# Attention layer with 16 heads: the last query tiles projected in a bank each, the last sums taken in halves, and a table load moved

## The chip, the cores and the metric

One core of one Trainium2 chip. The metric is the device time of one launch in microseconds (us); less is better. "The timed runs" are unprofiled executions; the profile is one further execution, recorded by the hardware profiler.

## What is computed

x is 4096 rows of 256 float32. The layer is

```
xn  = layernorm(x)
out = x + attention(xn) + ffn(xn)

attention: q, k, v = split(xn @ w_qkv); 16 heads of 16 columns
           softmax(q k^T / 4, causal) @ v, heads joined, @ w_out
ffn:       xn @ base_W^T + base_b + adapter(xn)
           adapter: one expert of 8, chosen once from the means of xn and xn^2;
           relu(xn @ down + bd) @ up + bu, @ conv^T + bc
```

## The kernel before

The program has two blocks. `layernorm_projections` walks over 8 chunks of 512 rows: VectorE (DVE) takes mean and variance, ScalarE (ACT) the square root of the variance (`root`, L658), DVE normalises (L732), TensorE (PE) transposes, ACT copies the transposed chunk and sums its squares (L663, L666), and PE projects it to q, k and v. q and k are written to memory as two float16 parts each and loaded back in another layout. Ahead of chunk 0 the weights of q and k get a scale: ACT squares them (L652), PE adds the squares up over the partitions (L825), DVE and ACT take the norm (L745, L671). ACT's queue holds, in this order: six weight loads, the squares (L652), `root(0)` (L658), the norm, and then the transposed chunk. A table of coefficients must be in place on ACT for each function; the compiler puts the loads in (ACT_TABLE_LOAD).

`attention` works on 32 items: 8 query chunks of 512 rows by 4 groups of 4 heads (`ORDER`; chunk 0 comes last, so items 28 to 31 are the causal triangle alone). An item has a step for each 128 keys, 576 steps in all, steps 572 to 575 in the last item. The pieces of work are:

- maxima: a first pass of scores (L990) whose row maxima DVE takes (L1155), a number of "units" that run ahead;
- scores of a step, two pairs of heads, in three PSUM banks of `s2` (L1015), then `exp` on ACT (L1089) into one of five slots of `probs`, and for the diagonal steps a causal cut on GpSimd (POOL), `select` (L1126);
- weighing: the step's probabilities times v, added up in the bank `acc` (L1048), in one or two pieces of columns; each piece is four matmuls, which the trace shows as eight records;
- at an item's end DVE transposes `acc` to `o_t` (`take_acc`, L1193) and takes reciprocals of the sums (L1197), POOL multiplies (`normalise`, L1118), and after every second item (a pair) DVE transposes the result to `on` (`put_back`, L1204);
- every second pair has both halves of a query chunk's heads, and is projected with w_out: `project` (L1005), four tiles of 128 rows, two matmuls a tile (four records): `on` of the first pair and of this one. The tile goes to one of two places in `s1` in turn, so that tile t waits until DVE has added tile t-2 to the feed-forward rows (`add_projection`, L1162). SyncE (SP) stores each tile (L928).

All queues are written out ahead by a planner, `Plan.run`, which follows PE, ACT, DVE and POOL with fixed costs (`Weights`) and picks the next piece for PE: a weighing goes in when it is due, when more than five steps are behind, or when it makes neither the next score nor the next unit late. By this plan the last steps stand on PE so:

```
score 574 (two pairs), score 575 (two pairs)
weigh 572 [0:256] [256:512], 573 [128:320] [320:512], 574 [256:512], 575 [384:512]
project pair 15, tiles 0 to 3
```

DVE's last duties, behind the addition of pair 13's last tile, are take and invert for items 28 to 31 with the puts of pairs 14 and 15 between, then the four additions of pair 15. POOL's are select 570 to 573, normalise 30, select 574, select 575, normalise 31. The matmuls of `project` carry float32 operands.

## Time and profile before

| | us |
|---|---|
| timed runs, median of 3 | 1560.77 (1558.11 to 1561.98) |
| the profiled execution | 1556.86 |
| its span, first to last instruction | 1555.1 |
| PE busy, share of the span | 95% |
| DVE | 88% |
| ACT | 80% |
| POOL | 8% |

The page gives the busy time of each engine, and the chain of work that ended last. A timeline row is: start, duration, engine, line, operation, what it writes and reads, how many were merged, and in brackets how long the engine sat idle before and what released it. Records of one matmul overlap, so that a record's own duration is more than its share of a merged row. The granted clock is a share of TensorE's full clock.

### The profile page before, as it was taken

The page shows a single profiled execution, that of the slowest core. Times are in us where ns is not written, and L with a number is a line of the kernel's source. Part 1 is how long each engine was busy: PE and PEld are TensorE (multiplying, and loading weights), DVE is VectorE, ACT ScalarE, POOL GpSimd, SP SyncE. Part 2 cuts the span into 40 slices and gives each one's busy share as a digit, 9 for nine tenths or more (in the row PEclk, how much of TensorE's full clock was granted, in tenths as well). Part 3 has the DMA queues.
Part 4 walks back from the last instruction along what each step waited for, and adds up shares of the span by engine and source line. Part 5 has one row for each costly group of instructions (what it writes and reads, how often), then busy time and mean ns, then how long its engine had stood idle before and what let it go on. Part 6 is the DMA issues. An engine that isn't in the chain of part 4 may idle for free.

```text
span 1555.1 us, 38813 instructions
## 1 busy us (share of the span) xinstructions
PE 1472.2 (95%) x15058; PEld 529.8 (34%) x15058; DVE 1376.2 (88%) x1693; ACT 1244.3 (80%) x2496; POOL 125.4 (8%) x197
## 2 busy tenths in 40 slices
PE   6999899999999999999999999999999999999987
PEld 3655333532232323233232332333323333333433
DVE  5537999889999999989999999999999999999842
ACT  4541888259899989989899988999888988998784
POOL 0002110210000000000000000000000000001122
PEclk9999999999999999999999999999999999999997
DMA  4997100320000000010000000000000001000000
GB/s 144 183 189 143 34 14 12 95 69 1 7 2 7 2 7 4 5 34 1 7 4 5 7 29 7 7 8 2 17 24 7 7 2 34 10 10 7 30 5 25
DMA packets 50176, 46.89 MB, mean 30 GB/s; under 512 B 7494, under 2 KB 49608, under 8 KB 49992
## 3 DMA queue, kind: packets, MB, share of 16 engines
q1 hardware_dynamic: 48762, 43.28, 11.6%
q8 instruction: 122, 2.00, 0.5%
q10 hardware_dynamic: 1234, 1.13, 0.2%
q14 instruction: 58, 0.48, 0.1%
HBM read 27.35 MB, written 16.78 MB: 28 GB/s over the span
## 4 chain that ended last, share of the span: by engine, by line
PE 74%; DVE 13%; ACT 3%; issue 2%; POOL 0%; POOLq 0%; ACTq 0%; DVEq 0%
PE acc L1048 32%; PE s L990 18%; PE s L1015 17%; DVE maxes L1155 11%; ACT probs L1089 3%; PE s L1005 2%; PE s L1029 2%; PE s L996 1%; PE s L1031 1%; DVE mrows L1187 1%; PE s L1021 0%; DVE o_t L1193 0%; DVE negmax L1176 0%; DVE mparts L1181 0%; DVE mparts L1182 0%
## 5 line engine op out<-in xcount | busy, mean ns | idle before, releaser
L1089 ACT ACTIVATE probs<-s 128x512 f32<-128x512 f32 (+3 forms) x2304 | 1168.4, 559 | 160.4 <-PE s L1015 102.3
L1155 DVE TENSOR_REDUCE maxes<-s 128x2 f32<-128x1024 f32 (+3 forms) x1152 | 1223.6, 1123 | 51.9 <-PE s L996 28.0
L1048 PE MATMUL acc<-probs,v_sb 128*17 128x256 f32 (+2 forms) x8704 | 660.4, 382 | 4.6 <-DVE o_t L1193 4.4
L1015 PE MATMUL s<-q_st,k_st 50*128 50x512 f16 (+3 forms) x2304 | 429.7, 369 | 34.1 <-ACT probs L1089 31.7
L990 PE MATMUL s<-k_st,q_st 48*128 48x512 f16 (+3 forms) x2304 | 425.5, 368 | 19.3 <-DVE maxes L1155 14.2
L990 PEld LDWEIGHTS s<-k_st,q_st 48*128 48x128 f16 x2304 | 118.5, 93 | 401.8 <-issue 397.4
L1048 PEld LDWEIGHTS acc<-probs,v_sb 128*17 128x17 f32 x8704 | 153.2, 96 | 258.1 <-issue 208.5
L1015 PEld LDWEIGHTS s<-q_st,k_st 50*128 50x128 f16 x2304 | 111.3, 93 | 256.8 <-ACT probs L1089 225.7
L1126 POOL TENSOR_SCALAR_AFFINE_SELECT probs<-probs 128x512 f32<-128x512 f32 x128 | 81.2, 634 | 1102.4 <-ACT probs L1089 1102.1
L996 PE MATMUL s<-mask,ident_b 64*128 64x128 bf16 x1024 | 71.4, 215 | 0.0
L839 PE MATMUL qk_ps<-late,wqkv 128*128 128x512 f32 x128 | 63.2, 640 | 5.2 <-DVE stage L793 4.0
L793 DVE TENSOR_TENSOR stage<-qk_ps,stage 128x512 f16<-128x512 f32 x32 | 21.5, 687 | 42.4 <-ACT stage L683 42.4
L1193 DVE STREAM_TRANSPOSE o_t<-acc 128x512 f32<-128x512 f32 x32 | 22.6, 706 | 37.8 <-PE acc L1048 37.4
L996 PEld LDWEIGHTS s<-mask,ident_b 64*128 64x128 bf16 x1024 | 49.7, 95 | 16.7
L1101 ACT ACTIVATE feed<-s 128x256 f32<-128x256 f32 x32 | 12.2, 384 | 50.0 <-PE s L1031 46.9
L683 ACT ACTIVATE stage<-qk_ps 128x512 f16<-128x512 f32 x32 | 19.0, 594 | 34.3 <-PE qk_ps L839 24.1
L1005 PE MATMUL s<-w_out,late 128*128 128x256 f32 x128 | 36.6, 415 | 3.5 <-DVE late L1204 2.6
L1133 POOL TENSOR_TENSOR feed<-feed,x_again 128x256 f32<-128x256 f32 x32 | 23.2, 724 | 205.6 <-ACT feed L1101 205.2
L839 PEld LDWEIGHTS qk_ps<-late,wqkv 128*128 128x128 f32 x128 | 25.6, 206 | 32.5 <-issue 26.0
L1029 PE MATMUL s<-wbase,late 128*128 128x256 f32 x128 | 36.4, 407 | 0.1
L1162 DVE TENSOR_TENSOR late<-s,late 128x256 f32<-128x256 f32 x32 | 13.5, 423 | 17.4 <-PE s L1005 16.6
L846 PE MATMUL vb_ps<-wqkv,late 128*128 128x256 f32 x128 | 28.9, 379 | 0.0
(81 smaller groups left out, 327.0 us busy)
## 6 DMA issues: line engine op xcount, KB each, us to landing
qk_parts<-stage SPq DMA_DIRECT2D x32, 256.0 KB, 3.8
k_st<-qk_parts SPq DMA_DIRECT2D x48, 128.0 KB, 6.0
q_st<-qk_parts SPq DMA_DIRECT2D x144, 32.0 KB
x_sb<-in_x SPq DMA_DIRECT2D x8, 512.0 KB, 8.7
x_again<-in_x SPq DMA_DIRECT2D x32, 128.0 KB, 2.2
rest_scratch<-feed SPq DMA_DIRECT2D x32, 128.0 KB, 1.7
late<-rest_scratch SPq DMA_DIRECT2D x8, 512.0 KB, 3.9
out<-late SPq DMA_DIRECT2D x32, 128.0 KB, 1.7
```

What stands on the lines that cost most here:

```text
L839: last = mm(qk_ps[:, u % 2, :], wqkv[:, h, u * P:(u + 1) * P], xnT[:, h, c * CH:(c + 1) * CH], start=(h == 0), stop=(h == 1))
L846: last = mm(vb_ps[:, t, 0:C], xnT[:, h, at:at + P], wqkv[:, h, 2 * C:3 * C], start=(h == 0), stop=(h == 1))
L990: last = mm(s1[:, slot + par, 0:n], q_at(SK, par, m, r, t * P, P), k_at(SK, par, 2 * g + r, at, n), start=True, stop=kc is not None)
L996: last = mm(s1[:, slot + par, n - P:n], ident[rows, i, :], mask[rows, i, :], start=False, stop=(i == 1))
L1005: last = mm(s1[:, slot, 0:C], on[:, at, t * P:(t + 1) * P], w_out[:, i, :], start=(i == 0), stop=(i == 1))
L1015: mm(s2[:, (b + par) % SCORE_BANKS, q0:CH], k_at(SM, par, 2 * g + r, kc * CH + i * P, P), q_at(SM, par, n, r, q0, CH - q0), start=True, st ...
L1029: mm(s2[:, b % SCORE_BANKS, 0:C], kept.xnT[:, h, at:at + P], kept.wbase[:, h, :], start=(h == 0), stop=False)
L1048: last = mm(acc[32 * j:32 * j + VW, a:b], v_sb[:, kc * NT + i, g * J + j, :], probs[:, mu % PROBS, j, a:b], start=(pos == 0 and a == q0), ...
L1089: nc.scalar.activation(probs[:, mu % PROBS, j, q0:CH], s2[:, b % SCORE_BANKS, q0:CH], ACT.Exp, scale=scale).then_inc(drained, 1)
L1126: nc.gpsimd.affine_select(out=sq, in_=sq, compare_op=ALU.is_ge, fill=0.0, base=0, pattern=[[0, J], [1, P]], channel_multiplier=-1).then_in ...
L1133: nc.gpsimd.tensor_tensor(feed[:, f % FEEDS, :], feed[:, f % FEEDS, :], x_again[:, f % FEEDS, :], ALU.add).then_inc(feed_ready, 1)
L1155: v.tensor_reduce(out=dst, in_=s1[:, slot:slot + 2, 0:n], axis=AX.X, op=ALU.max).then_inc(s1_read, 1)
```

## The change

Four edits.

1. ACT: ahead of the squares of the weights, one square root of a column of ones, into `std`, with a wait for it.
2. The planner: from the last item's first step on (`START[-2]`, step 572), a weighing also goes in whenever PE could start it before it could start the next score.
3. The last item's end: transpose and reciprocals, multiplication and transpose back go in two halves of 256 columns each (`finish_last`, `normalise_last`), with semaphores of their own. In DVE's queue both transposes and reciprocals come first, then both transposes back. `take`, `invert` and `put` of other items stay.
4. `project` of pair 15: each tile has a bank of `s1` to itself. Once pair 14 is in `on` and all earlier units have been read, the matmuls of the first pair's part are issued for all four tiles; then tiles 0 and 1 wait for the first half of `finish_last` and tiles 2 and 3 for the second, each with one matmul more. The additions and stores keep their order.

```diff
--- before.py
+++ after.py
@@ -247,6 +247,7 @@
             done = weigh_at + piece
             spared = (unit_at >= done or unit_due >= done - W.spare) and (score_at >= done or score_due >= done - W.spare)
             weigh = weigh_at < NEVER and (behind >= PROBS or weigh_at >= weigh_due or
+                                          step >= START[-2] and weigh_at < score_at or
                                           spared and (weigh_at < feed_at or not in_row_tiles and weigh_at <= now))
 
             fill_at, fill = NEVER, None
@@ -551,6 +552,7 @@
         set_up = sem("set_up")
         ssq_ready = sem("ssq_ready")
         ssq_sum = sem("ssq_sum")
+        warm = sem("warm")
         scale_step = sem("scale_step")
         total_ready = sem("total_ready")
         norm_ready = sem("norm_ready")
@@ -647,6 +649,9 @@
             act.wait_ge(set_up, 1)
             act.dma_start(bbase[R:R + 1, :], io["base_b"]).then_inc(w_in, DMA)
 
+
+            nc.scalar.activation(std[:, 0:1], ones[:, 0:1], ACT.Sqrt).then_inc(warm, 1)
+            act.wait_ge(warm, 1)
             act.wait_ge(wq_in, DMA)
             for n in range(2):
                 nc.scalar.activation(junk[:, :, 0:C], wqkv[:, :, n * C:(n + 1) * C], ACT.Square,
@@ -896,6 +901,11 @@
         l_ready = sem("l_ready")
         scaled = sem("scaled")
         on_ready = sem("on_ready")
+
+        last_taken = sem("last_taken")
+        last_l = sem("last_l")
+        last_scaled = sem("last_scaled")
+        last_put = sem("last_put")
         out_done = [sem(f"out_done{n}") for n in range(2)]
         block = ctx.enter_context(nc.Block())
 
@@ -904,6 +914,9 @@
 
         def q_at(rows, par, n, r, at, count):
             return q_st[par * HALF:par * HALF + rows, n % Q_SLOTS, r, at:at + count]
+
+        def out_bank(k, p, t):
+            return t if p == OUTS[-1] else 2 * (k % 2)
 
         def step_at(n, pos):
 
@@ -998,12 +1011,24 @@
                 last.then_inc(s1_ready, 1)
 
             def project(k, p, t):
-                slot = 2 * (k % 2)
-                pe.wait_ge(on_ready, p + 1)
-                wait(pe, s1_read, k - UNIT_SLOTS + 1)
+                bank = out_bank(k, p, t)
+                if p < OUTS[-1]:
+                    pe.wait_ge(on_ready, p + 1)
+                    wait(pe, s1_read, k - UNIT_SLOTS + 1)
+                elif t == 0:
+
+
+                    pe.wait_ge(on_ready, FIRST[p] + 1)
+                    pe.wait_ge(s1_read, k)
+                    for tile in range(NT):
+                        mm(s1[:, out_bank(k + tile, p, tile), 0:C], on[:, ON_PLACE[FIRST[p]], tile * P:(tile + 1) * P],
+                           w_out[:, 0, :], start=True, stop=False)
+                if p == OUTS[-1]:
+                    pe.wait_ge(last_put, t // 2 + 1)
                 for i, at in enumerate((ON_PLACE[FIRST[p]], ON_PLACE[p])):
-                    last = mm(s1[:, slot, 0:C], on[:, at, t * P:(t + 1) * P], w_out[:, i, :],
-                              start=(i == 0), stop=(i == 1))
+                    if p < OUTS[-1] or i == 1:
+                        last = mm(s1[:, bank, 0:C], on[:, at, t * P:(t + 1) * P], w_out[:, i, :],
+                                  start=(i == 0), stop=(i == 1))
                 last.then_inc(s1_ready, 1)
 
             def scores(n, pos, r):
@@ -1118,6 +1143,16 @@
                 nc.gpsimd.tensor_tensor(dst, o, l_rec[:, :].unsqueeze(2).broadcast_to([P, CH // 32, D]),
                                         ALU.mult).then_inc(scaled, 1)
 
+            def normalise_last():
+                wait(pool, on_ready, N_PAIRS - 1)
+                for half in range(2):
+                    blocks = slice(half * CH // 64, (half + 1) * CH // 64)
+                    dst = o_pair[:, :].rearrange("p (b h d) -> p b h d", h=2, d=D)[:, blocks, 1, :]
+                    o = o_t[:, :].rearrange("p (b c) -> p b c", c=32)[:, blocks, 0:D]
+                    pool.wait_ge(last_l, half + 1)
+                    nc.gpsimd.tensor_tensor(dst, o, l_rec[:, blocks].unsqueeze(2).broadcast_to([P, CH // 64, D]),
+                                            ALU.mult).then_inc(last_scaled, 1)
+
             def select(mu):
                 n = next(n for n in range(N_ITEMS) if START[n] <= mu < START[n + 1])
                 i = mu - START[n]
@@ -1138,8 +1173,10 @@
                     select(x)
                 elif kind == "sum":
                     add_x(x[1], x[2])
+                elif x < N_ITEMS - 1:
+                    normalise(x)
                 else:
-                    normalise(x)
+                    normalise_last()
 
         @block.vector
         def _(dve):
@@ -1155,11 +1192,11 @@
                 v.tensor_reduce(out=dst, in_=s1[:, slot:slot + 2, 0:n], axis=AX.X, op=ALU.max).then_inc(s1_read, 1)
 
             def add_projection(k, p, t):
-                slot, place = 2 * (k % 2), OUTS.index(p) % REST_SLOTS
+                bank, place = out_bank(k, p, t), OUTS.index(p) % REST_SLOTS
                 if t == 0:
                     dve.wait_ge(rest_in[place], (OUTS.index(p) // REST_SLOTS + 1) * DMA)
                 dve.wait_ge(s1_ready, k + 1)
-                v.tensor_tensor(rest[:, place, t, :], s1[:, slot, 0:C], rest[:, place, t, :], ALU.add)\
+                v.tensor_tensor(rest[:, place, t, :], s1[:, bank, 0:C], rest[:, place, t, :], ALU.add)\
                     .then_inc(s1_read, 1)
 
             def split_maxima(m):
@@ -1203,6 +1240,25 @@
                     dve.wait_ge(s1_ready, PLAN.out_unit[ON_READER[p], NT - 1] + 1)
                 v.transpose(on[:, ON_PLACE[p], :], o_pair[:, :]).then_inc(on_ready, 1)
 
+            def finish_last():
+
+                dve.wait_ge(av_done, N_STEPS)
+                dve.wait_ge(scaled, N_ITEMS - 1)
+                halves = [slice(half * CH // 2, (half + 1) * CH // 2) for half in range(2)]
+                for half, columns in enumerate(halves):
+                    v.transpose(o_t[:, columns], acc[:, columns]).then_inc(last_taken, 1)
+                    dve.wait_ge(last_taken, half + 1)
+                    blocks = slice(half * CH // 64, (half + 1) * CH // 64)
+                    v.reciprocal(l_rec[:, blocks], o_t[:, :].rearrange("p (b c) -> p b c", c=32)[:, blocks, D])\
+                     .then_inc(last_l, 1)
+                p = N_PAIRS - 1
+                dve.wait_ge(s2_ready, PLAN.place[None, last_fill(p), FT - 1] + 1)
+                if ON_READER[p] is not None:
+                    dve.wait_ge(s1_ready, PLAN.out_unit[ON_READER[p], NT - 1] + 1)
+                for half, columns in enumerate(halves):
+                    dve.wait_ge(last_scaled, half + 1)
+                    v.transpose(on[:, ON_PLACE[N_PAIRS - 1], columns], o_pair[:, columns]).then_inc(last_put, 1)
+
             v.memset(acc[:, :], 0.0).then_inc(acc_clear, 1)
             for k, u in enumerate(UNITS):
                 if u[0] is None:
@@ -1212,7 +1268,11 @@
                     if PLAN.last_unit[u[0]] == k:
                         split_maxima(u[0])
                 for kind, n in PLAN.sums_at.get(k, ()):
-                    if kind == "take":
+                    if kind == "take" and n == N_ITEMS - 1:
+                        finish_last()
+                    elif (kind, n) in (("invert", N_ITEMS - 1), ("put", N_PAIRS - 1)):
+                        continue
+                    elif kind == "take":
                         take_acc(n)
                     elif kind == "invert":
                         invert_sums(n)
```

## Rows read from the trace of the kernel before

**Rows 1.** The page, busy us of each engine, share of the span, instructions

```profile
PE 1472.2 (95%) x15058; PEld 529.8 (34%) x15058; DVE 1376.2 (88%) x1693; ACT 1244.3 (80%) x2496; POOL 125.4 (8%) x197
```

**Rows 2.** The page, chain that ended last, shares by engine

```profile
PE 74%; DVE 13%; ACT 3%; issue 2%; POOL 0%; POOLq 0%; ACTq 0%; DVEq 0%
```

**Rows 3.** Timeline of the first 40 us

```profile
4.88 1.28 ACT L652 ACT_TABLE_LOAD   x1 [4.88 <-issue]
...
9.58 0.17 DVE L720 TENSOR_SCALAR var<-mv 128x4 f32<-128x4 f32 x1
9.83 1.28 ACT L658 ACT_TABLE_LOAD   x1 [1.05 <-DVE var L720]
11.13 0.20 ACT L658 ACTIVATE std<-var 128x4 f32<-128x4 f32 x1
...
11.40 0.59 PE L825 MATMUL tp<-ssq,ones 128*128 128x2 f32 x2 [11.40 <-DMA bbase<-in_base_b]
...
13.68 0.15 DVE L745 TENSOR_SCALAR total<-tp 128x2 f32<-128x2 f32 x1
...
15.63 0.59 ACT L666 ACTIVATE junk<-tp 128x512 bf16<-128x512 f32 x1
```

**Rows 4.** Timeline, 1515 us to the end: up to the last weighing

```profile
1519.27 0.84 PE L1048 MATMUL acc<-probs,v_sb 128*17 128x256 f32 x16
...
1538.06 0.72 DVE L1193 STREAM_TRANSPOSE o_t<-acc 128x512 f32<-128x512 f32 x1 [6.81 <-PE acc L1048]
...
1539.56 0.23 PE L1015 MATMUL s<-q_st,k_st 50*128 50x128 f16 x2 [0.54 <-ACT probs L1089]
...
1540.22 0.23 PE L1015 MATMUL s<-q_st,k_st 50*128 50x128 f16 x2 [0.43 <-ACT probs L1089]
...
1540.38 4.04 PE L1048 MATMUL acc<-probs,v_sb 128*17 128x256 f32 x48
...
1541.06 0.64 POOL L1126 TENSOR_SCALAR_AFFINE_SELECT probs<-probs 128x512 f32<-128x512 f32 x1 [0.58 <-ACT probs L1089]
```

**Rows 5.** The same timeline, behind the last weighing

```profile
1544.49 0.72 DVE L1193 STREAM_TRANSPOSE o_t<-acc 128x512 f32<-128x512 f32 x1 [5.43 <-PE acc L1048]
1545.24 0.25 DVE L1197 RECIPROCAL l_rec<-o_t 128x16 f32<-128x16 f32 x1
1545.58 0.62 POOL L1118 TENSOR_TENSOR o_pair<-o_t,l_rec 128x256 f32<-128x256 f32 x1 [3.88 <-DVE l_rec L1197]
1546.29 0.71 DVE L1204 STREAM_TRANSPOSE late<-o_pair 128x512 f32<-128x512 f32 x1 [0.79 <-POOL o_pair L1118]
...
1547.06 5.41 PE L1005 MATMUL s<-w_out,late 128*128 128x256 f32 x16 [2.63 <-DVE late L1204]
...
1552.50 0.42 DVE L1162 TENSOR_TENSOR late<-s,late 128x256 f32<-128x256 f32 x1 [0.44 <-PE s L1005]
```

**Rows 6.** Stretches of line L1048: length; busy PE, PEld; granted clock; DMA

```profile
1540.70:1544.12 3.42, 3.42 (x44) 1.74 (x40) 0.50 0.00 0
1519.20:1520.20 1.00, 0.84 (x16) 0.37 (x16) 1.00 0.39 131
```

**Rows 7.** The same view of line L1005

```profile
1547.06:1550.95 3.89, 3.89 (x10) 3.16 (x11) 0.56 0.10 34
1550.95:1552.50 1.55, 1.51 (x7) 0.97 (x6) 1.00 0.25 85
```

**Rows 8.** Groups by line and shape: busy us, mean ns, idle before

```profile
L1187 DVE STREAM_TRANSPOSE mrows<-mparts 32x32 f16<-32x32 f16 x128 | 25.6, 200 | 2.4
...
L723 DVE RECIPROCAL rs<-std 128x4 f32<-128x4 f32 x8 | 1.4, 178 | 3.5 <-ACT std L658 3.5
```

**Rows 9.** The same view, POOL

```profile
L1274 POOL MEMSET const-float32-0.0<- 128x1 f32 x1 | 0.1, 98 | 0.3 <-issue 0.3
```

**Rows 10.** Stores of out: ns min/median/max of the issue

```profile
L928 SPq DMA_DIRECT2D out<-late x8: 332/332/339, 1514.2 to 1553.0; - x8
```

**Rows 11.** Waits, 30 to 160 us: us in total, times, longest

```profile
ACT stage L683 <- DMA qk_parts<-stage: 10.2, 3, 5.7
```

## The prediction

> **What bounds the kernel now.** I read the page first. PE is busy 95% of the span and DVE 88% [rows 1], and PE has 74% of the chain that ended last [rows 2]. So nothing that only relieves DVE or ACT in the middle matters, and the change touches nothing there: its edits lie in the first 14 us, where PE has hardly begun, and behind step 572, where nothing is left that could be done beside. At both ends the engines wait for each other in single file, and a microsecond taken from the file is one taken from the span. The timelines of the ends therefore carry the sum.
>
> **Head.** The timeline of the start [rows 3] shows ACT loading a table at 4.88 us, ahead of the squares of the weights, and a second at 9.83, once the variance of chunk 0 is there (9.58 + 0.17 = 9.75). The root itself runs at 11.13 for 0.20. DVE has nothing else to do meanwhile, and starts to normalise only when the root is there; behind that come `total` at 13.68, the transposes and the first projection. The change puts a root ahead of the squares, so that the load at 4.88 is the one for roots. Is it then kept? At 15.63 a square runs with the table of roots in place and no load before it, so this table serves squares too, and none is needed between. The load at 9.83 goes, and the root starts at about 9.83: 1.30 less (11.13 - 9.83). What is added, a root of one column (0.20 by the row of 11.13) and a wait, runs at 6.16, right behind the load, and ends at 6.4. Behind it in ACT's queue stand the squares, which PE can't use before 11.40, and behind them `root(0)`, which waits for DVE until 9.75. No DMA is passed: all six of ACT's loads stand ahead of it.
>
> What is late next: PE adds up the squares at 11.40, released by the last small weight load, and is through at 11.99. DVE's `total` waits for that. It runs now at 13.68, behind the normalising; 1.30 earlier is 12.38, still 0.39 behind 11.99. So the whole 1.30 passes. From there on everything is started by something computed, nothing by the clock on the wall: the loads of x that are still to come wait for the normalising, the writes for the stages. The shift passes through to the end. Bounds: 0, if the compiler puts a load back, and 1.30. A loss is excluded: another load at 6.4 would end at 7.7 and delay only squares that PE wants at 11.40. I take 1.3.
>
> The Trainium skill (ScalarE: Activation LUTs, What ACT_TABLE_LOAD costs) charges a switch of tables with a drain of some 1380 ns beside the 1283 ns of the load, 2.66 us together. The trace here has the 1.28, and the root directly behind it, but no such drain; by the page the gain of the head would be 2.7 and the time 1.4 us lower than I forecast.
>
> The same skill (ScalarE activation tables: per-element evaluation and per-set limits, Table sets in the compiler and the runtime) says that loads are placed for the longest run of functions that one set can serve. Taken alone that would have put the table of roots at 4.88 already; the trace has two loads, so the rule does not decide here.
>
> **Early weighings.** The timeline before the end [rows 4]: DVE has taken item 30 out of `acc` at 1538.06 + 0.72 = 1538.78, and the causal cuts of steps 572 and 573 are done, so PE could weigh step 572 from about 1538.85 on. Instead it issues the scores of 575 at 1539.56 and 1540.22, each held up by ACT's exponentials, and does all six pieces behind them, 48 records from 1540.38 to 1544.42. By the new rule the planner weighs when that can start before the next score can. Following its costs from score 574 on: the first piece of 572 comes between the second pair of 574 and the first of 575, the second piece between the two pairs of 575. Step 573 and later stay behind. (These costs give an order, no time.)
>
> What a piece costs: the row at 1519.27 is the second half of step 562 and all of 563, 256 + 128 columns in 0.84 us at a granted clock of 1.00 [rows 4, 6], 2.19 ns a column. The last six pieces are 256 + 256 + 192 + 192 + 256 + 128 = 1280 columns in 4.04 us. Of these, 3.42 us ran at a granted 0.50 [rows 6], the 1.2 GHz level, after two microseconds in which PE had only short scores to do. The other 0.62 us at full clock are 0.62 / 2.19 = 283 columns, so half clock did 997 in 3.42, 3.43 ns a column.
>
> The first piece, 256 × 2.19 = 0.56, runs 1538.88 to 1539.44 and delays nothing: the score behind it can't start before 1539.56. The second runs from 1539.8 to 1540.36 and delays the last scores by about 0.2, from 1540.22 to 1540.42. Behind them, exponentials, and with them the last cut on POOL, now 1541.06 to 1541.70, come 0.2 late: 1541.9. PE has 1280 - 512 = 768 columns left from 1540.6: 1.7 us at full clock, end 1542.3, which the last cut allows (1541.9 + 0.05 + 128 × 2.19 ns = 1542.2); 2.6 at half clock, end 1543.2. I take the middle, 1542.8, 1.6 less than 1544.42. Bounds: 2.1 and 1.2 by these two; and if the two early pieces also run at half clock (256 × 3.43 ns = 0.88 each), the last scores come 0.7 late and the end is 1543.8, a gain of 0.6. A loss is excluded as long as PE waits for nothing in the early pieces, and the two things they wait for (DVE's 1538.78, POOL's cut of 572) are past.
>
> **Last sums and projection.** Behind the last weighing stands the file [rows 5]: transpose 0.72, reciprocals 0.25, POOL 0.62, transpose back 0.71, PE from 1547.06, sixteen records to 1552.48, addition 0.42, store. From the last weighing to PE's last record that is 1552.48 - 1544.42 = 8.06. In 2.63 of them PE stands idle.
>
> After, PE goes on with the first pair's part at once, eight records, and needs the halves only for the other eight. When is the first half there? Half sizes aren't in the trace. A transpose of 32 columns is 0.200 [rows 8] and one of 512 is 0.72: 0.20 + 224 × 1.08 ns = 0.44 for 256. Reciprocals of 4 take 0.178 [rows 8] and of 16 0.25: 0.20 for 8. POOL's 256 columns take 0.62 and its least instruction 0.10 [rows 9]: 0.36 for 128. From the last weighing: transpose 0.07 to 0.51, reciprocals 0.54 to 0.74, second transpose to 1.19 and reciprocals to 1.42; POOL 0.83 to 1.19 and 1.51 to 1.87; transposes back 1.45 to 1.89 and 1.96 to 2.40. PE gets the first half at 1.94 and the second at 2.45.
>
> And how long is PE at its first eight records? At granted 0.56, ten records took 3.89; at 1.00, six took 1.55 [rows 7]: 0.39 and 0.26 each. So eight are 2.1 to 3.1 and end behind 1.94, and tile 2 comes at 2.1 + 1.0 or later, behind 2.45. DVE and POOL are covered by PE, by at least 0.15 for the first half; were a half as dear as a whole (the other bound), the first half would come at 2.9 and the second at 3.65, and PE would end at 5.1 at full clock (3.65 + 0.05 + two tiles of 0.52, with a little between), still under 6.2. The waits of a tile for the addition two before it are gone with the banks, but they cost nothing before: the sixteen records stand as one row without a gap [rows 5], with additions of 0.42 beside them. What the banks allow is that the first part runs ahead for all four tiles.
>
> So the sixteen records now run on end. All at full clock 4.1, all at half 6.2, now 5.42 with ten of sixteen at about half. The stretch with a granted 0.56 follows 2.63 us in which PE did nothing, and this idle time goes; so I expect more than half of the records at full clock: 4.8. With 0.05 to start, 8.06 becomes 4.85, a gain of 3.2 (bounds 1.8 and 3.9). Behind the last record nothing changes: one addition and one store. The last four tiles have two records each left, 0.5 to 0.8 us; an addition takes 0.42 and a store is issued in 0.33 [rows 10], so neither DVE nor SP falls behind.
>
> **Sum.** 1.3 + 1.6 + 3.2 = 6.1 us. The profiled execution took 1556.86 (span 1555.1): it would take 1550.8. It lies 3.9 below the median of the timed runs, 1560.77; against that, 1554.7. The lower bounds add up to 0 + 0.6 + 1.8 = 2.4, the upper to 1.3 + 2.1 + 3.9 = 7.3. About 0.3%, 4.7 us, is what a measurement of this kernel can tell from no change, and the timed runs themselves lie 3.9 apart.
>
> **Rivals.**
>
> Half clock to the end. PE's clock stays at 0.50 from 1540.7 until the last projection, whatever PE does. For it: most of the last weighings and of the last projection ran so [rows 6, 7]. Against: in the last projection the clock came back while PE worked on. Then weighing gains 1.2, the projection 1.8, with the head 4.3: 1556.5, inside 0.3%.
>
> The table isn't saved: the compiler loads for squares again at 6.4 and for roots at 9.8. Against it stands the square at 15.63. The gain is 4.8, the time 1556.0, at the edge of 0.3%.
>
> The early pieces only trade places: the planner, or a late cut, puts them where PE waits. Gain 6.1 - 1.6 = 4.5, 1556.3.
>
> The other side: the stall of the projection stage. In the first block ACT waits three times for the writes of q and k parts, once for 5.7 us [rows 11]. Loads of x and k share the engines with these writes, and all are 1.3 us earlier against nothing but each other. Should they fall so that another such wait comes up, it costs 5.7: one more leaves 6.1 - 5.7 = 0.4 of the gain, 1560.4; slower begins with a second, 1560.8 - 6.1 + 11.4 = 1566.1. Against: the order of every queue is the same, and the shift is common to all that matters.
>
> **How the numbers follow.** Forecast, gain 4.7 to 8: 0.66. Half clock, table or trade alone or together, gain 2.4 to 4.7: 0.22. One more stall, or a scatter of the runs that hides the gain: 0.07, within 0.3%. Two: 0.05. So faster 0.66, same 0.29, slower 0.05. The range is the sum's own bounds, 1553.5 to 1558.4, widened by half the spread of the runs, 2 us, below, and by less above, where little of the chance lies: 1551.5 to 1559.2.
>
> **What would show it.** Head: one table load before 100 us, `std` at about 9.8 and `total` at 12.4. Weighing: one piece, eight records, before each of the two last scores, and 32 records instead of 48 behind them. Projection: eight records of L1005 directly behind the last weighing, PE idle for less than 0.3 us, and 4.5 to 5.3 us from the last weighing to the last record. The forecast is wrong if PE is idle between the two parts, if the clock stays at half for all sixteen, or if the first part stands behind the wait for the sums.

## The result, and the profile after

| | before | after |
|---|---|---|
| timed runs, median of 20 each | 1561.05 (1554.04 to 1563.54) | 1554.74 (1545.55 to 1572.76) |
| ratio | | 0.9964, 95% interval 0.9950 to 0.9977 |
| the profiled execution | 1556.86 | 1559.05 |
| its span | 1555.1 | 1557.3 |

The ratio compares undisturbed runs alone and so leaves the 1572.76 out. The change takes 0.36%, 5.6 us; forecast were 6.1. But the profiled execution of the changed kernel is the longer of the two by 2.2 us, and its own runs lie 15 us apart. The profile shows both: an ending that is shorter, and a middle that nobody changed and that is longer. First the head, from the timeline of the changed kernel:

```profile
4.81 1.28 ACT L653 ACT_TABLE_LOAD   x1 [4.81 <-issue]
6.10 0.20 ACT L653 ACTIVATE std<-ones 128x1 f32<-128x1 f32 x1
...
9.32 0.17 DVE L725 TENSOR_SCALAR var<-mv 128x4 f32<-128x4 f32 x1
9.59 0.21 ACT L663 ACTIVATE std<-var 128x4 f32<-128x4 f32 x1 [1.01 <-DVE var L725]
...
11.34 0.58 PE L830 MATMUL tp<-ssq,ones 128*128 128x2 f32 x2 [11.34 <-DMA bbase<-in_base_b]
12.15 0.15 DVE L750 TENSOR_SCALAR total<-tp 128x2 f32<-128x2 f32 x1
```

One load, the squares served by it, the root 0.27 behind the variance instead of 1.55 [rows 3], and `total` at 12.15 instead of 13.68. Of these 1.53 us, 0.26 are luck (the variance was there at 9.32 instead of 9.58, since x had landed earlier); 1.27 are the table.

The ending, in the same timeline:

```profile
1546.31 0.72 DVE L1230 STREAM_TRANSPOSE o_t<-acc 128x512 f32<-128x512 f32 x1 [6.11 <-PE acc L1073]
...
1547.20 0.63 PE L1073 MATMUL acc<-probs,v_sb 128*17 128x256 f32 x8
...
1547.97 0.63 PE L1073 MATMUL acc<-probs,v_sb 128*17 128x256 f32 x8
...
1548.53 0.23 PE L1040 MATMUL s<-q_st,k_st 50*128 50x128 f16 x2
...
1548.68 1.79 PE L1073 MATMUL acc<-probs,v_sb 128*17 128x192 f32 x32
...
1550.06 0.13 PEld L1073 LDWEIGHTS acc<-probs,v_sb 128*17 128x17 f32 x8 [0.59 <-POOL probs L1161]
...
1550.40 1.99 PE L1024 MATMUL s<-w_out,late 128*128 128x256 f32 x8
1550.54 0.45 DVE L1249 STREAM_TRANSPOSE o_t<-acc 128x256 f32<-128x256 f32 x1 [3.22 <-PE acc L1073]
1551.02 0.20 DVE L1252 RECIPROCAL l_rec<-o_t 128x8 f32<-128x8 f32 x1
...
1551.37 0.89 POOL L1153 TENSOR_TENSOR o_pair<-o_t,l_rec 128x128 f32<-128x128 f32 x2 [1.37 <-DVE l_rec L1252]
...
1552.41 1.99 PE L1030 MATMUL s<-w_out,late 128*128 128x256 f32 x8
1553.22 1.65 DVE L1199 TENSOR_TENSOR late<-s,late 128x256 f32<-128x256 f32 x4 [0.47 <-PE s L1030]
```

Two pieces of eight records stand each before one of the two last scores, 32 records behind the last. At 1550.06 the weight load of the last piece waits 0.59 for POOL's cut, so the weighing can't end earlier in this order. Then PE goes on with eight records of the first part (1550.40) and eight of the second (1552.41) with nothing between. From the start of DVE's last take to PE's last record it is 1554.40 - 1550.54 = 3.86, where it was 1552.48 - 1544.49 = 7.99 [rows 5]. From the take of item 30 (1546.31) to the last take (1550.54) it is 4.23, where it was 1544.49 - 1538.06 = 6.43 [rows 4, 5]. The end has 6.3 us less from these two alone.

And the middle? The first exponential of the attention block is preceded by its table load, at 157.82 us before and 157.54 after:

```profile
157.54 1.28 ACT L1114 ACT_TABLE_LOAD   x1
```

So of the head's 1.5 us only 0.3 are left there. From that load to the take of item 30 it was 1538.06 - 157.82 = 1380.2 and is 1546.31 - 157.54 = 1388.8: 8.5 us more, although none of the edits touches this stretch. Where it comes from begins at the change from the first block to the second. These are the first score of the second block and the stretches behind it, before (a stretch is: length; busy PE, PEld, DVE, ACT, POOL; granted clock, DMA share, GB/s):

```profile
120.26 0.39 PE L990 MATMUL s<-k_st,q_st 48*128 48x512 f16 x2 [2.59 <-DVE acc L1206]
...
120.00:124.00 4.00, 3.74 (x12) 1.50 (x13) 2.28 (x3) 0.47 (x1) 0.00 (x0) 0.59 1.14 142
124.00:128.00 4.00, 4.00 (x20) 2.40 (x19) 3.12 (x4) 0.77 (x2) 1.07 (x2) 0.98 1.14 205
```

After, the same stage:

```profile
115.71 0.61 PE L1003 MATMUL s<-k_st,q_st 48*128 48x512 f16 x2 [2.70 <-DVE acc L1262]
...
112.00:116.00 4.00, 1.30 (x6) 0.54 (x6) 1.32 (x3) 0.18 (x1) 0.00 (x0) 0.92 1.08 212
116.00:120.00 4.00, 4.00 (x12) 1.67 (x11) 2.42 (x3) 0.47 (x1) 0.00 (x0) 0.50 1.12 200
120.00:124.00 4.00, 4.00 (x11) 2.37 (x11) 2.39 (x3) 0.39 (x1) 0.73 (x1) 0.50 1.15 163
124.00:128.00 4.00, 4.00 (x12) 1.52 (x10) 1.97 (x2) 0.39 (x1) 0.72 (x1) 0.50 1.15 148
```

At its first score the changed kernel is 4.55 us ahead, more than the head brought. Then TensorE's granted clock is at half, the 1.2 GHz level, for 13.6 us, where it was for 3.4 before, and nearly all of the lead is gone. In 4.00 us of busy PE there are 11 or 12 records; before, at nearly full clock, there are 20. Summed over stretches of 4 us, half clock made some 38 us of the span before and 55 after, and that although the ending had less of it.

### The profile page after: what moved, and what is told of

Same layout as the page of the kernel before. It is cut to its first block, busy times and chain, and to the rows that moved or that the text cites. A ratio compares the mean times of both kernels' runs of the same rounds, so it can differ in the third digit from the quotient of the medians.

```text
span 1557.3 us, 38815 instructions
## 1 busy us (share of the span) xinstructions
PE 1480.4 (95%) x15058; PEld 531.9 (34%) x15058; DVE 1377.0 (88%) x1696; ACT 1243.5 (80%) x2496; POOL 126.0 (8%) x198
## 4 chain that ended last, share of the span: by engine, by line
PE 74%; DVE 13%; ACT 3%; issue 2%; ACTq 0%; POOL 0%; DVEq 0%
PE acc L1073 32%; PE s L1003 18%; PE s L1040 17%; DVE maxes L1192 12%; ACT probs L1114 3%; PE s L1054 2%; PE s L1030 2%; PE s L1009 1%; PE s L1056 1%; DVE mrows L1224 1%; PE s L1046 1%; DVE o_t L1230 0%; DVE negmax L1213 0%; DVE mparts L1218 0%; DVE mparts L1219 0%
## 5 line engine op out<-in xcount | busy, mean ns | idle before, releaser
L1119 ACT ACTIVATE hT<-s,bdown 64x256 f32<-64x256 f32 x16 | 7.5, 469 | 26.8 <-PE s L1046 26.8
```

## The experiments

The first question was what moves the runs by more than the change. The kernels below were timed in three groups, each beside the kernel before on one chip.

### The kernel before, again

No edit.

> The kernel before, unchanged, to learn how its own time hangs on TensorE's clock. Theory A (the times of both kernels scatter because the clock falls to half in a differing number of stretches): its runs lie on one line of time against mean granted clock, some 1.5 us for each 0.001, between 1554 and 1564. Theory B (the scatter comes from transfers or from the launch): runs at one clock differ by as much as runs at different clocks.

Measured: 1561.19 us (1550.62 to 1567.03, 12 runs), ratio 0.9998 (0.9973 to 1.0023). Its profiled execution had a span of 1559.0, four more than the one of before. Theory A holds for most runs, though they range wider than the 1554 to 1564 expected. I fitted the 189 runs of the ten kernels that were timed with their clocks, the changed one's first twenty among them, with one level for each kernel and one slope over the mean granted clock: 1.28 us for each 0.001 (95% within 0.06), and 175 runs lie within 2.7 us of their line, with a standard deviation of 1.1. The other fourteen lie more than 3.2 us off and are left out of the fit; all lie above their line, by 4 to 13.5 us, in six of the ten kernels (1570.43 at 0.985 for the kernel before). For these Theory A is no explanation; one that would fit is shown last in this section. "At equal clock" below means this fit, with 95% intervals. It does not count what a kernel gains by keeping its clock up, as its clock is then taken as a given.

This profile also has the kernel before with full clock at its last weighings:

```profile
1543.64 0.72 DVE L1193 STREAM_TRANSPOSE o_t<-acc 128x512 f32<-128x512 f32 x1 [6.03 <-PE acc L1048]
...
1545.96 2.36 PE L1048 MATMUL acc<-probs,v_sb 128*17 128x256 f32 x48
...
1548.39 0.72 DVE L1193 STREAM_TRANSPOSE o_t<-acc 128x512 f32<-128x512 f32 x1 [3.75 <-PE acc L1048]
```

The 48 records that took 4.04 in [rows 4] take 2.36, and from take to take it is 4.75 instead of 6.43. The sixteen records of its last projection take 5.41 all the same, behind the same 2.63 of idle PE.

### The three parts alone

```diff
 head_only: the kernel before, and
+            nc.scalar.activation(std[:, 0:1], ones[:, 0:1], ACT.Sqrt).then_inc(warm, 1)
+            act.wait_ge(warm, 1)

 weigh_only: the kernel before, and
+                                          step >= START[-2] and weigh_at < score_at or

 ending_only: the changed kernel without these three lines
```

> Only the square root ahead of the squares. Theory A (the head's gain passes through 1500 us of later work): one table load before 100 us, total at 12.2 instead of 13.68, and the time 1.3 to 1.5 us less at equal clock. Rival (the waits for the writes of the projection stage take it back): the same head, but the first exponential of the second block where it stands before, 159.1, and no gain at equal clock.

> Only the planner's early weighings from step 572. Theory A: 32 records behind the last score instead of 48, 2.0 to 3.1 us from the last score's issue to the last weighing's end where it was 4.2 and 1.2 to 2.1 us less time at equal clock. Rival (the pieces trade places, the last cut bounds the end): less than 0.6 us.

> Only the halves, the banks and the first part ahead for the last pair. Theory A: 4.0 to 5.0 us from the last weighing to PE's last record instead of 8.06, time 3 to 4 us less at equal clock. Rival (most of the change's 5.6 us is clock and early weighings): less than 2.5 us.

| | median of 12 | ratio, 95% interval | mean clock | at equal clock, against before |
|---|---|---|---|---|
| head_only | 1562.28 | 1.0014 (0.9984 to 1.0043) | 0.9825 | -1.3 ± 0.7 |
| weigh_only | 1561.09 | 1.0011 (0.9985 to 1.0036) | 0.9832 | -1.0 ± 0.7 |
| ending_only | 1555.10 | 0.9970 (0.9942 to 0.9998) | 0.9868 | -2.9 ± 0.7 |
| the whole change (31 runs, with after_again) | | | 0.9864 | -4.2 ± 0.5 |

The kernel before stood at 0.985. As plain medians only the ending shows a gain. At equal clock each part has one. Head and weighing have the size of Theory A or a little less (1.0 where 1.2 to 2.1 was expected); the ending has 2.9 where 3 to 4 was expected and its rival asked for less than 2.5, which the interval doesn't exclude. The sum of the parts is 5.2 against 4.2 for the whole; with these intervals it is open whether they add up. In its profile head_only has `total` at 12.21 and one table load; yet the load of the attention block stands at 157.65, hardly under 157.82. Over all fourteen profiles that load lies between 152.8 and 164.1, so a single one can't show 1.3 us.

weigh_only confirms the order of the pieces, and its takes are 1542.03 and 1546.26, 4.23 apart. Against the two profiles of the kernel before this is 2.2 less where the clock was half, and 0.5 less where it was full. The old order has 6.43 in three of its four profiles (before, head_only, ending_only).

ending_only has 3.86 from the last take to the last record, as the whole change does; head_only has 7.97, weigh_only 9.28 (with more of its sixteen records at half clock):

```profile
1546.26 0.72 DVE L1194 STREAM_TRANSPOSE o_t<-acc 128x512 f32<-128x512 f32 x1 [3.23 <-PE acc L1049]
...
1548.83 6.71 PE L1006 MATMUL s<-w_out,late 128*128 128x256 f32 x16 [2.64 <-DVE late L1205]
```

That is weigh_only's: 6.71 for what took 5.41 in [rows 5]. Part of the ending's gain is that PE works on and these records find a full clock, and the fit at equal clock leaves that part out. The mean clock of the changed kernel's runs is 0.0015 above that of the kernel before, by the slope some 1.9 us; with the 4.2 at equal clock that makes 6.1. How much of the 0.0015 is the edit's doing and how much scatter no run separates.

### The whole change again, and without its head

```diff
 no_head: the changed kernel without
-            nc.scalar.activation(std[:, 0:1], ones[:, 0:1], ACT.Sqrt).then_inc(warm, 1)
-            act.wait_ge(warm, 1)
```

> The changed kernel once more, beside the two that are to be compared with it. At equal clock 4 us under the kernel before, as the sum of the three parts alone (1.2, 1.0 and 2.8 by the fit over the first runs). Theory A (the gain is a shorter ending, the scatter is the clock): median between 1552 and 1558, each run on the line of 1.2 us for 0.001 of mean clock. Theory B (the change also moves where the clock falls, to the worse by the earlier head): its mean clock outside the last 40 us below that of the kernel without the earlier head.

> The changed kernel without the square root ahead of the squares. Theory A (the head is worth 1.3 to 1.5 us and all of it arrives): 1.2 to 1.5 us more than the changed kernel at equal clock, and the same spread of clocks. Theory B (the earlier head puts idle time and falls of the clock together, which costs more than it brings): mean clock 0.002 higher, median 1 to 2 us lower than the changed kernel.

after_again: 1554.40 us (11 runs), ratio 0.9962 (0.9930 to 0.9993), mean clock 0.9868. no_head: 1555.54 (11 runs), 0.9977 (0.9946 to 1.0009), mean clock 0.9870. At equal clock no_head takes 1.5 ± 0.7 more than the changed kernel, the second estimate of the head beside head_only's 1.3, from other runs. Theory B asked for a clock higher by 0.002 and a lower median; it was higher by 0.0006 and the median 1.1 higher. head_only had the low clock that Theory B wants, but so had weigh_only, whose head is that of before. So Theory B isn't borne out.

### The halves, and the first part ahead

```diff
 sums_whole: the changed kernel, with one piece of 512 columns for the two halves, and
-                    pe.wait_ge(last_put, t // 2 + 1)
+                    pe.wait_ge(last_put, 1)

 first_part_late: the changed kernel without
-                    for tile in range(NT):
-                        mm(s1[:, out_bank(k + tile, p, tile), 0:C], on[:, ON_PLACE[FIRST[p]], ...
 (each tile's first part is issued beside its second)
```

> The changed kernel with the last sums in one piece instead of two halves; first part ahead and banks stay. Theory A (PE covers the sums): from the last weighing to PE's last record the wait for the whole is 2.6, so PE idles 0.5 at full clock, and the last record comes at 4.8 instead of 4.05, 0.5 to 0.8 us more. Rival (the first part alone does it): the last record at 4.1 to 4.3.

> The changed kernel with the first pair's part of each tile not issued ahead but beside its second part, behind the wait for the half; halves and banks stay. Theory A: PE idle for 2.0 from the last weighing to the first half, then sixteen records: 6.2 at full clock from the last weighing to the last record instead of 4.03, up to 8 if the clock falls. Rival (the halves are what counts): 5.0 or less.

sums_whole, one profiled execution alone. The timeline:

```profile
1547.26 1.99 PE L1024 MATMUL s<-w_out,late 128*128 128x256 f32 x8
1547.39 0.72 DVE L1249 STREAM_TRANSPOSE o_t<-acc 128x512 f32<-128x512 f32 x1 [3.22 <-PE acc L1073]
...
1550.07 1.99 PE L1030 MATMUL s<-w_out,late 128*128 128x256 f32 x8 [0.82 <-DVE late L1260]
```

PE idles 0.82 between the parts, and from the last take to the last record it is 1552.06 - 1547.39 = 4.67 against 3.86: the halves are worth 0.8.

first_part_late, one execution as well: PE stands still for 2.03 and then does sixteen records, 3.69 in its timeline row:

```profile
1550.50 1.78 PE L1069 MATMUL acc<-probs,v_sb 128*17 128x192 f32 x32
1554.32 3.69 PE L1026 MATMUL s<-w_out,late 128*128 128x256 f32 x16 [2.03 <-DVE late L1256]
```

From the first part's place (behind 1552.28) to 1558.01 it is 5.7, where 6.2 was expected and 4.0 is had with the first part ahead. So the first part ahead is worth 1.7 and the halves 0.8, each with the other in place. Together they are 2.5 of the 4.1 between 7.99 and 3.86. The rest is about what the clock accounts for: the sixteen records took 5.41 in the kernel before, behind 2.63 us of idle PE, and take 3.69 here, at a granted clock of 1.00 behind 2.03, which is 1.7 less.

### Moving the head the other way

```diff
 slow_head: the changed kernel, ahead of root(0)
+            act.wait_ge(var_ready, 1)
+            for turn in range(2):
+                nc.scalar.activation(std[:, 0:1], ones[:, 0:1], ACT.Exp).then_inc(warm, 1)
+                act.wait_ge(warm, 2 * turn + 2)
+                nc.scalar.activation(std[:, 0:1], ones[:, 0:1], ACT.Sqrt).then_inc(warm, 1)
+                act.wait_ge(warm, 2 * turn + 3)
```

> The changed kernel with two rounds of exponential and root, four table loads, ahead of the first root of the variance: 4 x 1.28 for the loads and 4 x 0.2 to 0.25 for the functions, 6.1 to 6.3 us more before total. Theory A (what the head gains or loses arrives at the end): 6 us more, median 1560.5, and 6 us at equal clock. Rival (the waits for writes in the projection stage absorb a shift of the head): less than 3 us.

Measured: 1567.61 us (1565.66 to 1571.96, 6 runs), ratio to the kernel before 1.0050 (1.0029 to 1.0071). That is 13 us above the changed kernel, 13.9 ± 0.9 at equal clock, where 6 was expected. `total` stands at 18.31, 6.2 later than 12.15, as written, and the table load of the attention block at 159.85, against a mean of 155.5 over six profiles with the changed head (after, after_again, head_only, sums_whole, fill_tail, weigh_more): 4.3 later. With the spread of that place (153.9 to 157.7 among the six) this doesn't speak for absorption, and the median even less, so the rival falls. But more than half of the loss comes later. From that load to the take of item 30 slow_head takes 5.8 us more than the first profile of the changed kernel, although its mean clock is the higher one (0.985 against 0.982). It is spread over nearly all items, mostly 0.2 to 0.6 at each, with 1.5 at one near the end. In the other profiles what the items differ by comes nearly all in steps of up to 3 us where the clock fell, with some 0.1 an item beside. What slows this one I can't say. This delay at the start cost at least its own length, and the run says no more.

### Filling PE's idle time

```diff
 fill_tail: the changed kernel, in scores(), ahead of the wait for a bank
+                if N_ITEMS - 3 <= n and 2 <= pos < (3 if n == N_ITEMS - 1 else 4):
+                    warm_up(3, 3)     # 3 x mm(s1[:, 3, 0:256], ident, mask), bfloat16, read by nobody

 fill_both: fill_tail, and behind the last product of the first block
+            for _ in range(8):
+                mm(vb_ps[:, 3, 0:2 * P], kept.ident_b[:, 0, :], kept.mask..., start=True, stop=True)
 (with waits for the constants and for v ahead of it)
 and ahead of pe.wait_ge(acc_clear, 1) in the second
+            warm_up(6, 3)
```

> The changed kernel with three matmuls of 256 columns in bfloat16, whose result nobody reads, ahead of each score of the last steps 566, 567, 570, 571, 574 and of no other. Theory A (the clock falls because PE idles between these scores): granted clock 1.00 in nearly all of the last 35 us where it was half for 10 to 14, and 3 to 5 us less time. Rival (the clock falls there whatever PE does in the gaps, or the fillers delay the scores as much as the clock gives back): no change within 1 us or up to 2 us more.

> As the kernel with fillers near the end, and 14 more of the same matmuls around the change of block at 113 us, where PE stands idle for 2.7 us: eight behind the last product of the first block, six ahead of the first unit of the second. Theory A (idle time of PE brings the half clock of 7 to 20 us behind that point): half clock between 108 and 140 us in none of it or 3.4 us, the first exponential 1 to 4 us earlier, median 1550 to 1553. Rival (the clock falls for the stalls of the projection stage before it, or for something that is not idle time): as without these fillers, 1554.5, and 7 us or more of half clock there.

fill_tail: 1554.47 us (11 runs), ratio 0.9968 (0.9937 to 0.9999). Its profile has a granted clock of 1.00 in each stretch of 4 us from 1516 to 1544, where the changed kernel had 0.50 to 0.87 in five of seven. Two of these, with the changed kernel first:

```profile
1520.00:1524.00 4.00, 4.00 (x18) 1.54 (x16) 0.85 (x2) 1.46 (x3) 0.00 (x0) 0.50 0.10 33
1532.00:1536.00 4.00, 4.00 (x38) 1.08 (x38) 0.00 (x0) 2.23 (x6) 1.26 (x2) 0.59 0.00 0
```

```profile
1520.00:1524.00 4.00, 3.08 (x27) 1.06 (x24) 0.25 (x1) 3.05 (x10) 1.97 (x4) 1.00 0.00 0
1532.00:1536.00 4.00, 3.77 (x52) 1.49 (x52) 0.97 (x2) 3.22 (x9) 1.27 (x2) 1.00 0.00 0
```

fill_both, whose ending has the same fillers, has full clock from 1520 to its last record too; none of the other twelve profiles has it there. From the last tile of pair 13 to PE's last record fill_tail takes 27.3 us (fill_both 27.2), and in profiles with the same pieces of the ending 29.2 (after_again), 29.1 (slow_head), 28.3 (no_head) and 28.3 (after). So the falls of the clock there do hang on what PE does between the scores, and filling brings 1 to 2 us in a profiled execution, less than the 3 to 5 expected. The median did not move (0.0 against the 31 runs of the changed kernel, bootstrapped interval -2.6 to 3.8). Its mean clock was 0.9885 against 0.9864, by the slope 2.7 us; at equal clock it takes 2.8 ± 0.8 more than the changed kernel. The fillers cost what they give back. Part of that lies outside the span: the time exceeds it by 2.0 to 3.2 us in these eleven runs and by about 1.7 in all others, which stays open.

fill_both: 1547.79 us (1544.90 to 1552.81, 5 runs), ratio 0.9912 (0.9892 to 0.9931), clocks of 0.990 to 0.994. The profile shows the same places as above, at full clock:

```profile
112.00:116.00 4.00, 2.64 (x19) 1.69 (x18) 1.31 (x3) 0.38 (x1) 0.00 (x0) 1.00 1.06 239
116.00:120.00 4.00, 3.92 (x22) 2.00 (x19) 3.20 (x4) 0.47 (x1) 0.00 (x0) 1.00 1.14 137
120.00:124.00 4.00, 3.81 (x19) 1.87 (x17) 3.41 (x4) 1.24 (x3) 1.41 (x2) 1.00 1.15 187
```

The load of the attention block stands at 153.15. All thirteen other profiles had half clock between 112 and 140 us, from 3.4 to 20.5 us of it; this one has none there, though the DMA engines were as busy (1.06 to 1.15) as in the changed kernel. fill_both is faster than both kernels, by 0.88% against the kernel before, more than twice the change studied here, and 2 us below the range expected. The fourteen matmuls were not tried without the thirty.

### Early weighings for four items

```diff
 weigh_more: the changed kernel with
-                                          step >= START[-2] and weigh_at < score_at or
+                                          step >= START[-5] and weigh_at < score_at or
```

> The changed kernel with the planner's early weighings for the last four items (from step 560) instead of the last one. Theory A (between the scores of the last items PE has idle time that weighings can fill, and less idle time also keeps the clock up): 2 to 4 us less from the last tile of pair 13 to the end, where it is 28.3 to 29.2 now, median near 1552. Rival (ACT's exponentials pace these items, weighings put ahead delay the scores): no gain or up to 2 us more.

Measured: 1549.34 us (1547.56 to 1553.99, 5 runs), ratio 0.9928 (0.9907 to 0.9949), and 1.3 ± 1.0 less than the changed kernel at equal clock. From the last tile of pair 13 (1521.78) to the last record (1549.36) it is 27.6, 0.7 to 1.6 less where 2 to 4 was expected. The second half of Theory A, a clock that stays up, isn't borne out by this profile: 20.5 us of its ending ran at half clock, more than in any profile of the changed kernel. Why the median lies 5 us below the changed kernel's, with five runs, is therefore only in part explained. It too beats both kernels; with the fillers it was not tried.

### What the profile of first_part_late showed beside its ending

```profile
6.38 0.20 ACT L653 ACTIVATE std<-ones 128x1 f32<-128x1 f32 x1
...
21.36 0.59 PE L830 MATMUL tp<-ssq,ones 128*128 128x2 f32 x2 [21.36 <-DMA bbase<-in_base_b]
...
21.99 0.16 DVE L750 TENSOR_SCALAR total<-tp 128x2 f32<-128x2 f32 x1 [9.55 <-PE tp L830]
```

The small weight loads that PE waits for at its first instruction landed at 21.4 us instead of 11.0 to 11.7, and DVE stood still for 9.55. Its load of the attention block is at 164.08, and its 1562.41 us lie 8 above the changed kernel's median. The edit touches nothing there. Of the fourteen runs left out of the fit nine are 8.6 to 13.5 us too long for their clock, in five kernels; such a late load would fit, but they have no trace.

## Why the prediction came out right, and what it sized badly

**Total.** 6.1 us forecast, 5.6 measured by the ratio (interval 3.6 to 7.8), 6.3 by the medians. It came out by terms that were off on both sides, so that the closeness of the sum is in part luck.

**Head, 1.3.** Place and amount right: the load at 9.83 is gone, squares use the table of roots, and `total` isn't held by PE (0.58 from 11.34, through at 11.92, `total` at 12.15: 0.23 to spare where I had 0.39). That all of it arrives at the end rests on the two estimates at equal clock, 1.3 and 1.5. The price by the Trainium skill (ScalarE: Activation LUTs, What ACT_TABLE_LOAD costs), with a drain beside the load, would have given an estimate of 2.7; both kernels' traces have no such drain here, and slow_head's four loads stand at 9.68, 11.20, 12.71 and 14.23, 1.52 apart with a function of 0.2 between, which is the load's 1.28 and little else.

**Early weighings, 1.6.** The order was right piece by piece. The size was not a property of the edit: I set the old order's 4.04 us, most of it at half clock, against a new one at three quarters. The profiles showed 2.2 with half against full clock, beyond my bound of 2.1, and 0.5 with full against full; the timed runs showed 1.0 ± 0.7 at equal clock. The failing step is the reading of [rows 4] as the cost of six pieces, when it is the cost of six pieces in that clock; before_again's 2.36 is the same row in another execution. The prices of a column were off too. 2.36 us for 1280 columns is 1.84 ns each, not the 2.19 of a short row. And the stretch at half clock holds 44 of the 48 records [rows 6], so that the 0.62 us outside it did far fewer than the 283 columns I gave them. PE's new end hung on POOL's last cut, as I had it for full clock.

**Last sums and projection, 3.2.** The order of the file was right to the tenth: halves of 0.45 and 0.40 (I had 0.44), reciprocals 0.20 (0.20), POOL's 0.402 each (0.36), PE never idle between its parts. The gain was 4.1, beyond my bound of 3.9: all sixteen records ran at full clock, 3.86 from the last take. I had put 4.85, with "more than half of the records at full clock", and the bound itself took 0.26 a record where the records run at 0.25. From the last weighing it is 3.9, outside the 4.5 to 5.3 that I had named as the sign. The first half was there only just ahead of PE: the transpose back ends at about 1552.36 and PE's first part at 1552.39, where I had 0.15 to spare. And all at half clock isn't 6.2, which came from a stretch at 0.56: the sixteen records of weigh_only, at 0.50 throughout, took 6.71.

**The rivals.** Half clock to the end didn't come: of the eight profiles with the new ending only weigh_more has its first eight records at half (3.20 for them instead of 1.99). The table was saved. The pieces did not trade places. The stall at the projection stage came in another form: not a second wait for the writes, but falls of the clock at 112 us and later, which cost the profiled execution more than the head had brought. ACT waits for the writes of the parts three times as before, for 7.9 us in all instead of 10.2.

**Range and chances.** I took 2 us for the scatter of the runs, from three of them (3.9 apart). Twenty runs lie 9.5 apart before and 15.3 after. The range held the median; single runs it did not.

**What the prediction missed.** It called the middle untouched and therefore equal. It is untouched, but it isn't equal from one execution to the next: take to take, the same code differs by steps, most of them of 1 to 3 us, in a dozen of its 31 stretches, and the gain of the change is no larger than a few of them.

## What to carry to other kernels

Read a duration at the end of a chain together with the granted clock of its stretch, and price the edit at both levels, since an edit that removes an idle gap can also remove the fall of the clock behind it (here sixteen records in 4.0 us instead of 5.4). Where single executions differ by more than the edit, compare at equal mean clock or take the stretch that the edit touches from several profiles; one profile before and one after had the wrong sign here. And look for PE's idle gaps before long stretches that PE bounds: fourteen matmuls of no use at a change of block, with thirty near the end, brought more than the whole change once more (0.52% by the two ratios); the thirty alone brought nothing.

## What the hardware showed that I had not expected

- The mean granted clock of an execution lies between 0.980 and 0.996 and goes with most of the scatter of its time: 1.28 us for each 0.001, in 175 of 189 runs.
- A gap of 2.4 to 2.7 us in PE's work at a change of block was followed by 13.6 us at half clock in three profiles and by 20.5 in one, with PE busy nearly all the while, but by 3.4 or some 6.9 in the other profiles without fillers there; what decides between them is open. In the changed kernel a stretch of 4 us then holds 11 or 12 records instead of some 20.
- With bfloat16 matmuls whose results are dropped the clock stayed up: 1.00 from 1516 to 1544 us in fill_tail, and none of the fall at 112 in fill_both.
- The first small weight loads landed once in fourteen profiles at 21.4 us instead of 11.0 to 11.7.
- Four extra table loads at the start cost 6.2 us there and 13 to 14 at the end. Open.
